# Row sums and first layer of a four-layer graph kernel as one triangular front of two sweeps; first tiles of two later layers loaded early

### What is the reference?

```python
def L0(x, adj, W, b):                       # layer 0
    adj_hat = adj + eye(n)
    d = 1 / sqrt(adj_hat.sum(axis=1))       # row sums of the whole matrix
    return ((d[:, None] * adj_hat * d[None, :]) @ x) @ W.T + b

def L1(x, adj, weight):                     # layer 1, the same row sums
    return relu((adj_hat * dinv[:, None] * dinv[None, :]) @ (x @ weight))

# layer 2: two steps of nucleus attention (top-p over every row of 3327 logits), and of
# adj_hat / row sums and adj_hat / column sums applied to the features
# layer 3: (1 - t) * (x @ W) + t * (adj @ (x @ W))

for layer in (L0, L1, L2, L3):
    h = relu(layernorm(x))
    x = x + layer(h, adj)
# x: 3327 x 256 float32, adj: 3327 x 3327 float32
```

### Which lines change?

`adjR` is gone. The phases rowsum, normalisation and layer 0 become one phase, the front, with all steps written out and a ring of four adjacency buffers. The first sweep loads every tile of `adjT` whole. For tile t VectorE adds the 26 blocks elementwise (a reduction over the block index, read with a stride of 128 elements), a matmul with ones adds the partitions, and the power -0.5 of that one column scales `Ha[t]`. At once the blocks j <= t of the tile are multiplied with `Ha[j]`, and ScalarE keeps the scaled partial result in `Hc[t]`. The second sweep loads only the blocks j > u of tile u (n = NT + u), multiplies them, adds `Hc[u]` and carries the tile through to `Hb`. Column sums are taken from the lower blocks in sweep one and from the upper ones in sweep two. At the end of the front the first two tiles of layer 1 are loaded, and at the end of the attention phase the first two of layer 3; `layer()` then starts its own loads at tile 2.

```diff
@@ helper layer() keeps two uses @@
-        def layer(name, src_t, rowsum=False, rhs=None, plus_self=True, evac=None, dst_t=None,
-                  nxt=None, weight=None, hnext=None, colsum=False):
+        def layer(name, src_t, rhs, evac, dst_t, bufs):
...
-                                src = adjR[u].rearrange("i (j q) -> i j q", q=P) if rowsum else adjT[u]
-                                sp.dma_start(adj2[par], src).then_inc(adj_in[par], 16)
+                            if live[0] and later(u, 2):
+                                sp.wait_ge(agg_done, u - 1)
+                                sp.dma_start(bufs[par], adjT[u]).then_inc(adj_in[par], 16)
...
+                                    pe.wait_ge(adj_in[par], 8 * u + (0 if par == 0 else -8))
...
@@ the front, in place of three phases @@
-        layer("rowsum", xin_t, rowsum=True, nxt="dense", weight=W0T, hnext=Ha)
...
-        layer("layer0", xin_t, rhs=Ha, evac="layer0", dst_t=x1_t, nxt="dense", weight=W1g, hnext=Hb, colsum=True)
-        layer("layer1", x1_t, rhs=Hb, evac="layer1", dst_t=x2_t, nxt="attention")
+        with phase_semaphores(nc, "front_") as s:
+            RING = 4
+            ring = [square(adj[:])] + [square(E[:, k]) for k in range(RING - 1)]
+            w1 = K2[:, 0:DC * D].rearrange("p (c f) -> p c f", c=DC)
+            part = xn[:, :, 0:P]
+            acc = banks[0:2]
+            rsum = tr[:, 0]
...
+            sweeps = NT + NT - 1
+            hTf = kq[:, 0]
+            def blocks(n):
+                return (0, NT) if n < NT else (n - NT + 1, NT)
             with nc.Block() as block:
+                @block.sync
+                def _(sp):
+                    def load_adj(n):
+                        j0, j1 = blocks(n)
+                        sp.dma_start(ring[n % RING][:, j0:j1], adjT[n % NT, :, j0:j1]).then_inc(adj_in[n % RING], 16)
+                    def load_x(m):
+                        sp.dma_start(xt[:, m % 2], xin_t[m % NT]).then_inc(x_in[m % 2], 16)
+                    load_x(0)
+                    load_adj(0)
+                    load_x(1)
+                    sp.dma_start(wd[:], W0T.rearrange("(c p) f -> p c f", p=P)).then_inc(w_in, 16)
+                    load_adj(1)
+                    load_adj(2)
+                    sp.dma_start(w1, W1g.rearrange("(c p) f -> p c f", p=P)).then_inc(w_in, 16)
+                    for t in range(NT):
+                        sp.wait_ge(normed, t + 1)
+                        load_x(t + 2)
+                        if t >= 1:
+                            sp.wait_ge(agg_done, t)
+                            sp.wait_ge(col_done, t)
+                        load_adj(t + 3)
+                    for u in range(NT):
+                        n = NT + u + 3
+                        if n < sweeps:
+                            sp.wait_ge(agg_done, NT + u)
+                            sp.wait_ge(col_done, NT + u)
+                            load_adj(n)
+                        if u >= 1:
+                            sp.wait_ge(xnew, u)
+                            sp.dma_start(x1_t[u - 1], xn[:, (u - 1) % 2]).then_inc(x_out[(u - 1) % 2], 16)
+                            if u + 1 < NT:
+                                load_x(NT + u + 1)
+                    for k in range(2):
+                        sp.wait_ge(agg_done, sweeps)
+                        sp.wait_ge(col_done, sweeps)
+                        sp.dma_start(ring[k], adjT[k]).then_inc(first_in, 16)
+                    sp.wait_ge(xnew, NT)
+                    sp.dma_start(x1_t[NT - 1], xn[:, (NT - 1) % 2]).then_inc(x_out[(NT - 1) % 2], 16)
+                    for q in range(2):
+                        sp.wait_ge(x_out[q], 16 * (NT // 2))
+                    sp.wait_ge(first_in, 32)
+                @block.tensor
+                def _(pe):
+                    mm = nc.tensor.matmul
+                    def turn(m):
+                        pe.wait_ge(normed, m + 1)
+                        if m >= 1:
+                            pe.wait_ge(hT_ready, m)
+                        for c in range(DC):
+                            last = nc.tensor.transpose(misc[:, c * P:(c + 1) * P], cc[:, m % 2, c * P:(c + 1) * P], ident[:])
+                        last.then_inc(transposed, 1)
+                    def project(m, weight):
+                        pe.wait_ge(hT_ready, m + 1)
+                        if m >= 1:
+                            pe.wait_ge(dense_copied, m)
+                        for c in range(DC):
+                            last = mm(dense[:, 0:D], hTf[:, c * P:(c + 1) * P], weight[:, c], start=(c == 0), stop=(c == DC - 1))
+                        last.then_inc(dense_done, 1)
+                    pe.wait_ge(w_in, 32)
+                    for t in range(NT + 1):
+                        u, v = t, t - 1
+                        if u < NT:
+                            turn(u)
+                            pe.wait_ge(reduced, u + 1)
+                            if u >= 1:
+                                pe.wait_ge(rs_copied, u)
+                            mm(rsum[:, 0:2], part[:, u % 2], ones[:], start=True, stop=True).then_inc(rs_done, 1)
+                        if v >= 0:
+                            pe.wait_ge(adj_in[v % RING], 16 * (v // RING + 1))
+                            if v >= 2:
+                                pe.wait_ge(agg_copied, v - 1)
+                            for j in range(v + 1):
+                                if j == v:
+                                    pe.wait_ge(dense_copied, v + 1)
+                                mm(acc[v % 2][:, 0:D], ring[v % RING][:, j], Ha[:, j], start=(j == 0), stop=False)
+                            mm(acc[v % 2][:, 0:D], ident[:], Ha[:, v], start=False, stop=True).then_inc(agg_done, 1)
+                        if u < NT:
+                            project(u, wd)
+                    for r in range(NT + 2):
+                        u, w = r, r - 2
+                        if w >= 0:
+                            turn(NT + w)
+                        if u < NT - 1:
+                            n = NT + u
+                            pe.wait_ge(adj_in[n % RING], 16 * (n // RING + 1))
+                            if u >= 2:
+                                pe.wait_ge(lifted, u - 1)
+                            else:
+                                pe.wait_ge(agg_copied, n - 1)
+                            for j in range(u + 1, NT):
+                                last = mm(acc[u % 2][:, 0:D], ring[n % RING][:, j], Ha[:, j], start=(j == u + 1), stop=(j == NT - 1))
+                            last.then_inc(agg_done, 1)
+                        if w >= 0:
+                            project(NT + w, w1)
+                @block.scalar
+                def _(act):
+                    go = nc.scalar.activation
+                    def lift(m):
+                        act.wait_ge(transposed, m + 1)
+                        if m >= 1:
+                            act.wait_ge(dense_done, m)
+                        go(hTf, misc[:, 0:D], ACT.Copy).then_inc(hT_ready, 1)
+                    def normalise(m):
+                        if m < NT:
+                            act.wait_ge(x_in[m % 2], 16 * (m // 2 + 1))
+                        else:
+                            act.wait_ge(xnew, m - NT + 1)
+                        if m >= 2:
+                            act.wait_ge(transposed, m - 1)
+                        ln_act(act, ln, m, m % 2, (xt if m < NT else xn)[:, m % 2], cc[:, m % 2], ACT.Relu).then_inc(normed, 1)
+                    normalise(0)
+                    for t in range(NT + 1):
+                        u, v = t, t - 1
+                        if u < NT:
+                            lift(u)
+                        if u + 1 < NT:
+                            normalise(u + 1)
+                        if v >= 0:
+                            act.wait_ge(powd, v + 1)
+                            act.wait_ge(agg_done, v + 1)
+                            go(Hc[:, v], acc[v % 2][:, 0:D], ACT.Copy, scale=d0[:, v:v + 1]).then_inc(agg_copied, 1)
+                    for r in range(NT + 2):
+                        if r >= 2:
+                            lift(NT + r - 2)
+                        if r < NT:
+                            normalise(NT + r)
                 @block.gpsimd
                 def _(pool):
+                    tt = nc.gpsimd.tensor_tensor
+                    ln_pool(pool, ln, 0, 0)
+                    for u in range(NT):
+                        pool.wait_ge(rs_copied, u + 1)
+                        tt(d0[:, u:u + 1], rs[:, u:u + 1], expo[:, 0:1], ALU.pow).then_inc(powd, 1)
+                        if u + 1 < NT:
+                            ln_pool(pool, ln, u + 1, (u + 1) % 2)
+                    for u in range(NT):
+                        q = u % 2
+                        pool.wait_ge(x_in[q], 16 * ((NT + u) // 2 + 1))
+                        tt(xt[:, q], xt[:, q], bias0[:], ALU.add).then_inc(pre, 1)
```

(175 more changed lines are left out.)

99 lines of the change are left out of this document (13 added, 86 removed).

### Where does the old version spend its time?

The page is one execution under the profiler, slowest core; times in us unless marked ns, Lnnn a source line. Parts: engine busy times, 40 slices in busy tenths (PEclk is TensorE's granted clock), DMA queues, the critical chain, the costliest instruction groups (busy, mean ns, idle before and its releaser), DMA issues. The chain is left out here.

```text
span 3825.5 us, 40987 instructions
## 1 busy us (share of the span) xinstructions
PE 3197.3 (84%) x13212; PEld 2306.7 (60%) x13212; DVE 2541.8 (66%) x3666; ACT 1886.7 (49%) x2348; POOL 934.3 (24%) x2268
## 2 busy tenths in 40 slices
PE   3399989997899999999875878666896888785999
PEld 2278878885667676777642445433453454453888
DVE  5633310001999989898939999999999999993000
ACT  2211111114778787888844556444664665551000
POOL 1212211111212121231302332223442334252111
PEclk9999989998999999999987989888998999897999
DMA  8644434442122121222221111111211111112454
GB/s 292 233 165 148 160 123 151 168 151 83 54 59 59 54 67 53 69 63 57 61 68 43 48 50 42 48 38 43 57 56 34 52 49 51 47 30 79 168 182 147
DMA packets 131304, 344.36 MB, mean 90 GB/s; under 512 B 14224, under 2 KB 87120, under 8 KB 117840
## 3 DMA queue, kind: packets, MB, share of 16 engines
q1 hardware_dynamic: 131152, 342.50, 27.6%
HBM read 307.18 MB, written 35.26 MB: 90 GB/s over the span
## 5 line engine op out<-in xcount | busy, mean ns | idle before, releaser
L1124 DVE SCALAR_TENSOR_TENSOR U<-E,trial 128x3327 f32<-128x3327 f32 x208 | 778.0, 3740 | 0.0
L681 PE MATMUL bank<-Hc,PT 128*128 128x256 f32 x2704 | 640.3, 389 | 55.2 <-ACT PT L841 55.1
L681 PEld LDWEIGHTS bank<-Hc,PT 128*128 128x128 f32 x2704 | 523.7, 195 | 184.9 <-ACT PT L841 79.0
L721 PE MATMUL bank<-big,adj 128*128 128x512 f32 x1352 | 611.4, 603 | 0.0
L694 PE MATMUL tr<-ident,E 128*128 128x128 f32 x1352 | 206.9, 297 | 374.8 <-DVE E L1173 374.8
L323 PE MATMUL bank<-big,adj 128*128 128x256 f32 x2028 | 452.2, 384 | 39.6 <-DMA adj<-adjT 39.6
L808 ACT ACTIVATE junk<-E,neg_c 128x3327 uint8<-128x3327 f32 x156 | 479.2, 3072 | 5.1
L808 ACT ACTIVATE junk<-E,neg_3c 128x3327 uint8<-128x3327 f32 x156 | 478.3, 3066 | 0.0
L721 PEld LDWEIGHTS bank<-big,adj 128*128 128x128 f32 x1352 | 254.3, 193 | 330.1 <-issue 329.0
L323 PEld LDWEIGHTS bank<-big,adj 128*128 128x128 f32 x2028 | 388.3, 193 | 95.4 <-issue 22.9
L323 PE MATMUL bank<-big,E 128*128 128x256 f32 x2028 | 444.1, 379 | 0.0
(11 more groups left out here) (196 smaller groups left out, 3623.7 us busy)
## 6 DMA issues: line engine op xcount, KB each, us to landing
adj<-adjT SPq DMA_DIRECT2D x39, 1664.0 KB, 6.9
E<-adjT SPq DMA_DIRECT2D x39, 1664.0 KB, 7.0
adj<-adjT SPq DMA_DIRECT2D x104, 448.0 KB, 3.4
adj<-adjT SPq DMA_DIRECT2D x104, 384.0 KB, 3.4
adj<-adjR SPq DMA_DIRECT2D x13, 1664.0 KB, 7.9
E<-adjR SPq DMA_DIRECT2D x13, 1664.0 KB, 8.4
xt<-xin SPq DMA_DIRECT2D x52, 128.0 KB, 6.8
x_d<-xn SPq DMA_DIRECT2D x52, 128.0 KB, 1.7
```

The lines of the kernel that those rows point to most:

```text
L681: last = mm(axp[:, 0:D], PT[k % 2][:, h, i * P:(i + 1) * P], Hc[:, j], start=(k == 0 and h == 0 and i == 0), stop=(k == SLOTS - 1 and h == ...
L721: last = mm(agg[:, 0:w], adj[:, j], rhs[:, j], start=(j == 0), stop=False)
L1124: V_.scalar_tensor_tensor(out=U[:, 0:N], in0=e, scalar=point, in1=e, op0=ALU.is_ge, op1=ALU.mult, accum_out=found))
```

### How long did it take before?

| | before |
|---|---|
| time, median of 3 | 3827.89 us |
| time of the profiled execution | 3827.27 us |
| its span | 3825.5 us |
| TensorE (PE) busy | 3197.3 us (84%) |
| VectorE (DVE) busy | 2541.8 us (66%) |
| ScalarE (ACT) busy | 1886.7 us (49%) |
| GpSimd (POOL) busy | 934.3 us (24%) |
| granted TensorE clock, mean | 0.931 |
| moved to and from HBM | 342 MB |

### What was predicted before the run?

Loads were taken to bound the rowsum phase and TensorE layer 0. From 3828 us, 71 us for the front (ending about 470 against 541.5 us) and 12 us for early loads gave 3745 us, between 3710 and 3800.

### Did it help?

New time over old: 0.9741, so faster.

The changed kernel took 3731.61 us (median of four runs, 3729.3 to 3732.36), the kernel before 3830.19 us beside it. The ratio is 0.9741 with a 95% interval of 0.9724 to 0.9758: faster by 99 us. The forecast was 3745 us.

A forecast was written before the change was run, and what follows sets the result against it.

The forecast's parts named there:

- the gain is overlap: Front: the change removes no product, 351 fall into sweep one and 325 into sweep two; a gain of 71 us.
- Early loads: Before layers 1 and 3: about 6 us each off waits of 9.13 and 8.41 us, 12 us together.
- The first nine steps of sweep one: Sweep one: nine steps bound by loads and VectorE, about 6.5 us each (58 us); the other 18 TensorE's, 169 us.
- main rival: Sweep one: strided reduction at twice 3.62 us binds nearly all of it, gives 65 us back (3810 us); no chance given.
- the slower outcome: Sweep one: strided reduction at three times 3.62 us binds at about 14.5 us a step, near 3915 us; slower 0.05.
- Between the two sweeps: Front, between sweep one and sweep two: 5 us, counted in the sum for the front's end.
- The last twelve steps of sweep two: End of sweep two: short for TensorE, set by the chain through GpSimd, about 5.3 us each, 64 us.
- The sixteen steps before them: Sweep two, the long steps: 280 products, 139 us.
- allowance of 12 us: Front: 12 us for slower products after idle TensorE and new waits, moving its end from 458 to about 470 us.

### Why was the prediction right, and which of its terms were wrong?

The main cause of the measured 99 us is the triangle: products of layer 0 run under the reductions for the row sums, where TensorE had little to do. With the products, and the column sums that go with them, moved from the first sweep to the second, and the ring, the missing barrier and the early loads kept, the kernel took 3805.01 us against 3731.61 us, 73 us more. Of these, 66 us are a later end of the front. That is less than the 152 us that 351 products of 0.43 us take, because sweep one grows: it ends at 269.9 us in the full change and at 200.6 us without products and column sums, while the rest of the front shrinks from 327 to 191 us. The net is 135 - 69 = 66 us. Of the 69 us, 31 have come by the 21st tile, where VectorE still sets the pace; by the durations of its rows, 0.41 to 2.94 us a step, it is the column sums, and not the products, that make sweep one longer up to there. No run kept the column sums in the second sweep beside the triangle of products, though VectorE has room there: it is busy for 54 of the 136 us of the long steps.

*No product is removed, and the gain is overlap.* This was right. Nor are the fewer bytes the gain: when the second sweep loads whole tiles again, only 8.5 of the 99 us are lost. The remaining 14 us of the front, which it has without the triangle too, I put down to the 26 identity products of 0.43 us, 11 us, that then lie under the row sums, and to the first tile, whose 26 products took 13.8 us before the change, where TensorE came from a wait of 21.9 us, and 11.3 us there; that is worked out from the traces, not isolated.

*Early loads take 12 us from the waits before layer 1 and the last layer.* Right: with these loads alone taken out, the kernel took 3744.11 us, 12.5 us more. From before the change to after it, the two waits fell by 7.0 and 6.8 us.

*The first nine steps of sweep one are bound by loads and VectorE at 6.5 us each, the other 18 by TensorE.* This was wrong. Twenty steps belonged to VectorE, which had no idle time in them and no wait for a load, at 6.7 us rising to 9.5 us. The cause is the one that the forecast named as its main rival, the reduction that reads elements 512 bytes apart: 5.85 us against 3.61 us for the same shape over neighbouring elements, 1.62 times, and not the 2 times that this rival needed for 3810 us or the 3 times of the slower outcome. The Trainium skill, "SBUF — State Buffer" (section "Door 1: The DMA port swizzle"), has a penalty when each access goes to a new line of 16 bytes. By that rule the reduction with the stride is the slower one, and the trace agrees, 5.85 us against 3.61 us; the runs compare only distances of 4 and 512 bytes, so where between them the cost begins is not shown. Sweep one took 247 us from 22.7 us on, where the forecast's sum had 227 us. With neighbouring elements it took 222 us, and the front ended 26 us earlier.

*Between the two sweeps 5 us are lost.* They were not: TensorE went from the last product of one sweep to the first of the next at 269.9 us. A wait of 5 us lay at the other end instead, inside the 247 us: TensorE waited until 32.5 us for both weight matrices, although the first reduction had ended at 28.4 us and only the first matrix is used in sweep one, and VectorE stood idle for 5.06 us.

*The last twelve steps of sweep two take 5.3 us each, set by the chain through GpSimd.* The chain was right, the size was not. The twelve took 55 us, not 64: 4.6 us each on average, 4.36 us where GpSimd does nothing in a step but one addition of xn, five small operations and one bias addition, and starts the next at once. *The sixteen steps before them take 139 us.* That sum was wrong by the forecast's own terms, 280 products at 0.44 us and 1.3 us of other work a step, which give 144 us; the steps took 136 us. Sweep two took 191 us, where the forecast's sum had 203 us.

*12 us are allowed for products slowed by an idle TensorE and for new waits.* That the forecast end of the front came this close is in part luck: the errors above nearly cancel (20 us longer, 5 us not needed, 12 us shorter), and most of the allowance of 12 us was left over. The front ended at 461.3 us, 9 us before the forecast. The early loads gave 2 us more than 12. With 2 us elsewhere and 3 us between the profiled pair and the medians, these are the 16 us between the forecast gain of 83 us and the measured one of 99 us.

### What carries over to other kernels?

When one pass over a matrix waits for a reduction of the whole, look for the part of the second pass that needs only what has been reduced so far; here it moved half of the products under the first pass. What it brings is bounded by how much the first pass grows, so price every operation of the merged step, access pattern and growing side work (here the column sums) included, and find the step at which the limiting engine changes. Load the next phase's first tiles while the last chain of this phase drains: doing this for two layers was worth 12.5 us.

### What did the runs show of the hardware?

- A VectorE sum of 3328 float32 per partition took 3.61 us over neighbouring elements and 5.85 us over elements 512 bytes apart, in groups of 26 in both cases.
- In the kernel without products in sweep one, TensorE's granted clock was 0.64 on average from 22.5 to 200.5 us: 1.00, the full 2.4 GHz, from 22.5 to 50 us, and 0.50, the lower level of 1.2 GHz, from 80 to 110 us. In the same stretch of the full change it was 0.96. Having little to do did not by itself go with the lower level: before the change TensorE ran only 156 matmul records in the 157.5 us of the rowsum phase, at a granted clock of 1.00.
- Nor does the granted clock alone say how long a small product takes. The four records of the product with a weight matrix took 2.07 us in that rowsum phase at 1.00, 1.91 us in the kernel without products in sweep one, and 1.03 us in busy stretches of the full change. Why is not shown.

The windows view of the stretch, for the kernel without the products, for the full change, and for the rowsum phase before the change (window, length, busy time of PE, PEld, DVE, ACT and POOL, granted clock, DMA share, GB/s):

```profile
22.50:200.50 178.00, 103.04 (x260) 65.62 (x261) 163.13 (x83) 59.00 (x176) 47.07 (x152) 0.64 0.78 283
```

```profile
22.50:200.50 178.00, 143.40 (x633) 118.96 (x634) 171.99 (x106) 50.36 (x147) 38.48 (x126) 0.96 0.63 229
```

```profile
22.50:180.00 157.50, 64.72 (x156) 42.12 (x156) 103.00 (x53) 51.56 (x156) 33.96 (x130) 1.00 0.80 289
```
